# Softplus terms of a selective scan summed by accumulating DMAs, and the product with the input at the chunk's last step

### What does this kernel compute?

```python
xn = _layernorm(x, ln_w, ln_b)
xin, res = jnp.split(xn @ in_proj_w.T, 2, axis=-1)
xin = silu(causal_depthwise_conv(xin) + conv_b)          # 384 channels
dt, Bm, Cm = jnp.split(xin @ x_proj_w.T, [48, 64], axis=-1)
delta = jax.nn.softplus(dt @ dt_proj_w.T + dt_proj_b)
# per channel d and state n (16 states), over time:
#   h = exp(delta * A) * h + delta * Bm * xin ;  y = sum_n h * Cm
y = (scan(xin, delta, A, Bm, Cm) + xin * D) * silu(res)
h = h + y @ out_proj_w.T
# then layer norms, softmax router over 8 experts, top 2, per-token expert FFN, added to h
```

### What does the change do?

The two DMAs (e plus the small difference into `du`, then `du` into `delta`) become three, each straight into `delta`: e, the small difference, the logarithm. They are issued at steps 10, 11 and 12, each after the one before has landed. VectorE's addition of the logarithm is gone; its product with the input stands after the last scan of step 15 and not in step 14, and the first spread of the next chunk comes after it. ScalarE waits for the third DMA before the next chunk's decays. On ScalarE the router rows (`post_norm_out`) go out ahead of `softplus_minus` in step 11. The scatters of GpSimd are placed at other steps.

```diff
-SCATTERS = {0: (0,), 4: (1, 2), 12: (3,), 13: (4, 5, 6), 14: (7,)}
+SCATTERS = {0: (0, 1), 4: (2, 3), 14: (4, 5, 6, 7)}
...
-            def add_terms(c):
+            def add_term(c, term):
 
                 s = c % 2
-                pool.wait_ge(minus_done, c)
+                ready, src = ((exp_done, du[:, s, :, :]), (minus_done, sp_one[:, :, :]), (ln_done, sp_ln[:, :, :]))[term]
+                pool.wait_ge(ready, c)
+                if c > 1 or term > 0:
+                    pool.wait_ge(terms_added, 16 * (3 * (c - 1) + term))
                 settle(pool, passed)
-                nc.gpsimd.dma_start(du[:, s, :, :], sp_one[:, :, :], accum_op=ALU.add).then_inc(corrected, 16)
-
-            def add_correction(c):
-
-                s = c % 2
-                pool.wait_ge(corrected, 16 * c)
-                settle(pool, passed)
-                nc.gpsimd.dma_start(delta[:, s, :, :], du[:, s, :, :], accum_op=ALU.add)\
-                    .then_inc(correction_added, 16)
+                nc.gpsimd.dma_start(delta[:, s, :, :], src, accum_op=ALU.add).then_inc(terms_added, 16)
...
-                        if n == 11:
-                            add_terms(c + 1)
-                        if n == 12:
-                            add_correction(c + 1)
+                        if n in (10, 11, 12):
+                            add_term(c + 1, n - 10)
...
-                act.wait_ge(delta_ready, c + 1)
                 if c == 0:
+                    act.wait_ge(delta_ready, 1)
                     act.wait_ge(gates_taken, 2)
+                else:
+                    act.wait_ge(terms_added, 48 * c)
+                    settle(act, passed)
...
-                        if n == 11:
-                            softplus_minus(c + 1)
                         if n == 12:
                             last_part(c + 1)
                     if begun and n == 11:
                         post_norm_out(c - 1, 0)
                         post_norm_out(c - 1, 1)
+                    if more and n == 11:
+                        softplus_minus(c + 1)
...
             def softplus_end(c):
                 s = c % 2
-                dve.wait_ge(ln_done, c)
-                dve.wait_ge(correction_added, 16 * c)
-                nc.vector.tensor_tensor(delta[:, s, :, :], delta[:, s, :, :], sp_ln[:, :, :], ALU.add)\
-                    .then_inc(delta_ready, 1)
                 dve.wait_ge(silu_done, 2 * c + 1)
-                dve.wait_ge(delta_ready, c + 1)
+                dve.wait_ge(terms_added, 48 * c)
+                settle(dve, passed)
                 nc.vector.tensor_tensor(du[:, s, :, :], delta[:, s, :, :], u_sb[:, s, :, :], ALU.mult)\
                     .then_inc(du_ready, 1)
...
-                    if n + 1 < N or more:
+                    if n + 1 < N:
                         spread_b(c, n + 1)
...
-                        if n == 14:
-                            softplus_end(c + 1)
                     if begun and n == (15 if more else 14):
                         find_slots(c - 1)
                     scan(c, n, MT - 1)
+                    if more and n == N - 1:
+                        softplus_end(c + 1)
+                        spread_b(c, N)
```

More of the change, by code:

```diff
@@ L337, in mamba_moe @@
             minus_done = sem("minus_done")
-            corrected = sem("corrected")
-            correction_added = sem("correction_added")
+            terms_added = sem("terms_added")
             middle_taken = sem("middle_taken")
```

### What does the profiler show before the change?

The page is one execution under the profiler, slowest core; times in us unless marked ns, Lnnn a source line. Parts: engine busy times, 40 slices in busy tenths (PEclk is TensorE's granted clock), DMA queues, the critical chain, the costliest instruction groups (busy, mean ns, idle before and its releaser), DMA issues. The chain is left out here.

```text
span 1190.2 us, 14226 instructions
## 1 busy us (share of the span) xinstructions
PE 1073.8 (90%) x4458; PEld 625.6 (53%) x4458; DVE 837.6 (70%) x1232; ACT 682.2 (57%) x1228; POOL 680.7 (57%) x336
## 2 busy tenths in 40 slices
PE   9988899999889899998888987766999999999995
PEld 3333343434434344343443433323688899998895
DVE  5599899999999989989999998999432111111111
ACT  3767667757956866774684684444453444444441
POOL 6666556656776676766667666766434333333333
PEclk9999899999999989989999997889999999999998
DMA  3111311311331141142123114136168878888772
GB/s 70 50 38 53 89 42 47 89 70 44 79 97 43 53 120 57 43 99 77 43 77 97 46 53 125 55 116 169 48 165 191 200 194 192 203 201 197 189 176 24
DMA packets 92684, 119.65 MB, mean 101 GB/s; under 512 B 9970, under 2 KB 81090, under 8 KB 92608
## 3 DMA queue, kind: packets, MB, share of 16 engines
q1 hardware_dynamic: 75616, 94.16, 27.5%
q0 software_dynamic: 16992, 24.58, 11.1%
HBM read 92.87 MB, written 17.95 MB: 93 GB/s over the span
## 5 line engine op out<-in xcount | busy, mean ns | idle before, releaser
L627 POOL TENSOR_TENSOR hc<-hst,c_bc 128x1536 f32<-128x1536 f32 x126 | 434.3, 3447 | 245.7 <-DVE hst L1577 245.7
L1188 PE MATMUL y_ps<-hc,ident 128*128 128x512 f32 x756 | 375.1, 635 | 2.6 <-POOL hc L627 2.6
L1188 PEld LDWEIGHTS y_ps<-hc,ident 128*128 128x128 f32 x756 | 147.1, 202 | 180.0 <-issue 175.6
L893 ACT ACTIVATE decay_ps<-delta,a_neg 128x512 f32<-128x512 f32 x256 | 170.3, 683 | 111.4 <-DVE hst L1577 110.7
L659 POOL DMA_INDIRECT out<-ys,token x72 | 111.8, 1553 | 196.6 <-issue 74.5
L1592 DVE TENSOR_TENSOR dbu<-du,b_bc 128x1536 f32<-128x1536 f32 x128 | 221.1, 1727 | 2.2 <-PE b_bc L1172 2.2
L1577 DVE TENSOR_TENSOR_SCAN hst<-decay_ps,h_last,dbu 128x512 f32<-128x512 f32 x128 | 155.8, 1257 | 2.6 <-ACT decay_ps L893 2.6
L1013 ACT ACTIVATE xp<-tr,affine 64x256 f32<-64x256 f32 (+3 forms) x160 | 77.4, 535 | 137.0 <-PE tr L1298 136.4
L1320 PE MATMUL hp<-xp,w_sb 64*128 64x256 f32 (+1 forms) x1440 | 154.6, 367 | 0.0
L1577 DVE TENSOR_TENSOR_SCAN hst<-decay_ps,dbu 128x512 f32<-128x512 f32 x128 | 148.2, 1199 | 5.4 <-ACT decay_ps L893 5.1
L1320 PEld LDWEIGHTS hp<-xp,w_sb 64*128 64x128 f32 x1440 | 127.9, 190 | 20.3 <-issue 8.0
(11 more groups left out here) (233 smaller groups left out, 1287.4 us busy)
## 6 DMA issues: line engine op xcount, KB each, us to landing
c_bc<-c_scratch SPq DMA_DIRECT2D x64, 512.0 KB, 3.7
w_sb<-w SPq DMA_DIRECT2D x40, 576.0 KB, 5.4
w_sb<-w SPq DMA_DIRECT2D x40, 288.0 KB, 4.0
w_sb<-w SPq DMA_DIRECT2D x40, 192.0 KB, 4.0
xt<-lists SPq DMA_DIRECT2D x32, 197.0 KB, 4.6
du<-sp_one POOLq DMA_DIRECT2D x7, 768.0 KB, 8.3
delta<-du POOLq DMA_DIRECT2D x7, 768.0 KB, 5.8
w_sb<-w SPq DMA_DIRECT2D x40, 96.0 KB, 3.9
```

Source lines behind the costliest of these rows:

```text
L627: nc.gpsimd.tensor_tensor(hc[:, n % HS, :, :], hst[:, n % 2, :, :], c_bc[:, (n // CG) % 2, n % CG:n % CG + 1, :].broadcast_to([P, MT, CH]) ...
L893: nc.scalar.activation(decay(c, n, m), delta[:, s, m, :], ACT.Exp, scale=a_neg[:, m, n:n + 1]).then_inc(decay_ready, 1)
L1188: mm = nc.tensor.matmul(y_ps[:, m, :], ident[:, :], hc[:, n % HS, m, :], start=False, stop=(n == N - 1))
```

### How fast was the old version?

| | us |
|---|---|
| median of 3 runs | 1187.47 (1186.99 to 1188.07) |
| the profiled execution | 1191.95 |
| its span | 1190.2 |
| TensorE matmul busy | 1073.8 (90%) |
| VectorE busy | 837.6 (70%) |
| ScalarE busy | 682.2 (57%) |
| GpSimd busy | 680.7 (57%) |

### Did it help?

The edit hardly moved the run time (-0.49%).

The changed kernel takes 1182.01 us in the median (1178.38 to 1185.78, 7 runs), the kernel before 1187.85 us on the same chips (1184.62 to 1190.7, 7 runs). The ratio is 0.9951, interval 0.9932 to 0.9969: faster by 5.8 us. The forecast was 1167 us, range 1161 to 1176 us. The profiled execution of after took 1183.28 us, its span is 1181.4 us.

The account below looks back on a forecast made before the run. It took VectorE as the limit in the scan chunks: 1187.5 - 21.9 = 1165.6 us, with about 1.5 us left for new border waits, so 1167 us, range 1161 to 1176 us.

Parts of the forecast that it names:

- shortens the chunk one for one: Scan chunks: work taken out of VectorE's order shortens the chunk equally, unless something else comes last; 21.9 us together.
- mostly two waits: VectorE in the scan chunks: its idle time, 1.7 us before 85 products, was said to be mostly two waits.
- the allowance of 1.5 us: Chunk border, fewer scans between the first two spreads: about 1.5 us left for new small waits.
- only moved: Chunk end on VectorE: the product with the input and the next chunk's first spread are only moved.
- The removed addition and DMA wait: Seven chunk ends on VectorE: logarithm addition gone, 12.5 us, and accumulating DMA wait gone, 9.4 us; together 21.9 us.
- The three serial DMAs: Steps 10 to 12: each lands in 5.8 to 8.3 us, three in about 17 to 25, within VectorE's over 30.
- The rival: Steps 11 and 12: DMAs hold GpSimd, last term lands late, 4 us lost per chunk, 1193.6 us; slower given 0.05.
- The scatters: GpSimd, step 14: four scatters of 1.06 us or more delay its step 15 product, needed only one step later.
- The router rows: Rows out 1.5 us sooner may take part of VectorE's 6.7 us logits wait; counted as nothing.

### Why was the prediction wrong?

**The main cause.** The change took its work off VectorE as forecast, but it also put the first spread of the next chunk (VectorE's product of B with delta times input, which frees TensorE for the next broadcast of B) behind the last scan of step 15, and that turned the chunk border from VectorE's to TensorE's. From the first spread on TensorE has a fixed sequence to do: a broadcast of B, the sums of step 14, a convolution, the next broadcast, 9.2 us at the sixth border (643.63 to 652.83 us). VectorE used to have three scans and `find_slots` between the first two spreads and now has two scans, so it waits, 1.92 us there. From spread 1 to spread 6 of the chunks it lost 15.7 us in all, 2.3 to 4.0 us at each of five borders. With the product and the first spread put back ahead of the last scan, and all else as changed, the kernel took 1162.95 us instead of 1182.01 us. With only the spread moved in the kernel before, it took 1200.06 us instead of 1187.89 us. And with the spread left late but three of four taps left out of the two convolutions of TensorE's sequence, it took 1165.37 us.

**The clock has its part in it.** How late VectorE's spread for state 2 came, the one that waits for TensorE's second broadcast, follows the time that the sums of step 14 took in the changed kernel: 2.0 to 2.2 us late where they took 5.15 to 5.33 us (second, fourth and sixth border), 0.8 us where they took 4.44 us (third and fifth), not at all where they took 2.74 us (first border; the broadcast was done 0.9 us before VectorE needed it, and the chunk lost nothing). With only the spread moved in the kernel before, the sums of the first border took 4.44 us, and the same spread came 1.0 us late. At the seventh border, where the sums took 5.33 us but no convolution follows, it was not late, and the chunk lost 0.3 us. By these rows the lost time needed the late spread, the whole sequence and the lower clock together. Why the sums came out at one rate or the other is open: in the kernel before they took 2.74 us after TensorE had stood still 2.88 us, and 4.44 us after 2.05 us at the fourth border. No run held the clock up with the spread left late.

**What bounds the chunks.** The prediction read from VectorE's small idle time (1.7 us before 85 spreads) that what is taken out of its order shortens the chunk one for one, unless something else comes last. With the product and the first spread put back, 24.9 us came (1162.95 against 1187.89 us), a little more than the 21.9 us forecast, but that the numbers are so near is in part luck. Only 12.2 us came at the chunk's end: the addition (12.4 us) and the wait for the DMA (9.4 us) were gone, but VectorE's product with the input took 8.2 us more in seven cases, as it ran beside GpSimd's product there, and scans took 1.7 us more. Another 12.4 us came between spread 6 and spread 15 of the chunks, where the change takes nothing away: VectorE's waits for the logits were shorter by 6.7 us, those for decays by 4.4 us, those for the broadcast by 1.7 us. The kernel before with only the first spread moved gained 7.7 us there too, with the addition and the wait for the DMA still in it, so the removed work did not give them; why these waits shrank was not tried. In the changed kernel this stretch gave 4.6 us, and without that nothing would have been gained (15.2 us at the chunk's end against 15.7 us lost behind it).

The prediction also took VectorE's idle time before the change for mostly two waits, for the DMA and for the logits. They were 16.1 of 33.8 us, without the 8.1 us at the first expert tile; the waits for decays (7.8 us) and for the rows of the output projection (4.7 us) were left out. And little idle time tells what ends last, not how near the next one is: at the sixth border TensorE had waited for VectorE only 0.38 us at its second broadcast, and the change took one scan, 1.2 us, and about 1.7 us of `find_slots` out of what VectorE does meanwhile.

**The step that failed** was the allowance of 1.5 us for "new small waits at the chunk border, where fewer scans now stand between the first two spreads", and with it the statement that the first spread is "only moved". The place was named and its size was taken from nothing: it was 15.7 us. TensorE's order between the two broadcasts was not added up.

**The removed addition and DMA wait** were put at 12.5 and 9.4 us, 21.9 us at the chunk's end. The addition and its wait are gone; from spread 15 to spread 1 of the next chunk 15.2 us came. Of the rest 3.5 us are a new wait of `find_slots` for TensorE's ranks, which it reaches sooner by a spread, 0.8 us a wait for decays in the first chunk, and 1.4 us longer scans and a longer copy; about 1 us is not traced. The late spread alone added 3.7 us in that stretch.

**The three serial DMAs** held as forecast: 5.8 to 6.5 us to land in the median, 7.5 us at most, and VectorE never waited for them. GpSimd stood idle 26.3 us ahead of 14 of their issues (1.9 us in the mean, 3.0 us at most; the profile names no releaser, but in the program the wait there is for the landing before), and its products were in time. The rival, that GpSimd is held and VectorE loses 4 us a chunk, did not come about.

**The scatters** at their new steps were counted as harmless, which they are, but not as needed: at their old steps the changed kernel took 1189.87 us, 7.9 us more. In `find_slots` a VectorE operation of 64 elements in each partition with both inputs in SBUF then meets GpSimd's product, in one case taking 3.64 us instead of 0.23 us and ending 0.09 us after it; all seven cost 13.3 us instead of 2.5 us. The Trainium skill, page "SBUF — State Buffer", section "Who interferes with whom", says that a VectorE instruction with two SBUF inputs contends with a GpSimd instruction that reads SBUF. The same section of the Trainium skill calls the ports that the two share an exclusive lock. This trace agrees: 3.64 us beside GpSimd's 3.43 us. Which of the two came first it does not tell: VectorE's record starts 0.12 us before GpSimd's and ends after it.

**The router rows** were counted as nothing, and that was right: with the old order back it took 1181.9 us. The logits' wait fell from 6.7 to 1.2 us in the changed kernel, to 2.6 us with the old order, and to 2.5 us with only the first spread moved in the kernel before, so it moved for another reason. In the seventh chunk TensorE made the logits at a granted clock of 0.50 in the kernel before (715 to 720 us) and at 0.89 in the changed one (714 to 718 us); why that stretch came out so was not tried.

### What carries over to other kernels?

When an instruction that releases another engine is moved later, add up what that engine has queued in its fixed order from that release to the next thing that is needed back, and compare it with what the moving engine has left to do: here 9.3 us against 7.4 us from the end of the first spread (643.57 us to 652.87 and to 650.95 us) at the sixth border. Add it up for the slower rate too: where the sums took 2.74 us the sequence fitted, where they took 4.44 us or more it did not. An engine that waited only 0.38 us for the bottleneck can be the next bottleneck. Moving its work within the same loaded stretch didn't help (with the convolution of step 14 moved behind the next broadcast the kernel took 1182.0 us); release the engine earlier, as with the spread put back (1162.95 us), or take work out of the stretch. And see where the time went, stage by stage, also when the total comes near the forecast.

### What was not expected of the hardware?

A tiny VectorE operation can cost as much as a large GpSimd one: 64 elements in each partition took 3.64 us beside GpSimd's product of 3.43 us, and in the kernel with the spread put back the product with the input took 2.92 us in the mean instead of 1.73 us, each time starting inside GpSimd's product and ending 1.6 us after it. The scans that read decays from PSUM were not lengthened (1.19 to 1.28 us, shortest to longest, in the changed kernel), while those with both inputs in SBUF took up to 1.82 us, that one beside a GpSimd subtraction of 1.15 us.

The granted clock of TensorE was 0.51 for the 5 us after it had stood still for 3.86 us, and six matmul records that take 2.74 us at full clock took 5.15 us. So a later release cost twice there: by its own lateness, and by the rate of what followed. At the first border, after 1.07 us of standing still, the same records took 2.74 us.
